# A scan whose output is computed with features on partitions

**Profiler page.** How to read it: one execution, slowest core, us unless ns; L and a number is a source line. 1 busy time by engine, 2 the same in 40 slices (tenths; PEclk the granted TensorE clock), 3 DMA queues, 4 the chain that set the end, 5 groups by cost and what they waited for, 6 DMA issues and landing times.

```text
span 562.6 us, 8079 instructions
## 1 busy us (share of the span) xinstructions
PE 445.1 (79%) x2099; PEld 299.6 (53%) x2099; DVE 295.6 (53%) x945; ACT 214.7 (38%) x575; POOL 240.6 (43%) x222
## 2 busy tenths in 40 slices
PE   0886979798999969999988999994694069999830
PEld 0344648554477664457657545783533057776620
DVE  5574854668954558895364697424362014444210
ACT  0465525345752535484442658232120012222200
POOL 3002442220253624765460478671477605554520
PEclk9996959779899968979995997995589569999975
DMA  8235431144000210000100010010002937788826
GB/s 272 91 119 183 171 111 47 37 138 165 23 1 32 76 38 5 4 22 1 39 1 0 2 26 2 0 40 0 1 4 50 304 98 186 209 223 222 227 56 130
DMA packets 37091, 47.22 MB, mean 84 GB/s; under 512 B 10199, under 2 KB 32004, under 8 KB 36576
## 3 DMA queue, kind: packets, MB, share of 16 engines
q1 hardware_dynamic: 28432, 42.38, 24.2%
q0 software_dynamic: 8624, 4.43, 4.9%
HBM read 29.07 MB, written 36.16 MB: 116 GB/s over the span
## 4 chain that ended last, share of the span: by engine, by line
PE 28%; POOL 20%; issue 20%; DVE 13%; SPq 8%; DMA 4%; ACT 4%; POOLq 1%; DVEq 0%; ACTq 0%
POOL expert_rows L635 9%; PE bank L1397 4%; PE bank L1386 4%; POOL state L659 3%; SPq L458 3%; PE bank L1551 3%; POOL xdec L647 2%; POOL y_off L654 2%; POOL rstd L602 2%; PE bank L1359 2%; DVE stats L937 2%; PE bank L1405 2%; PE bank L1698 2%; PE bank L1568 2%; SPq L561 1%
## 5 line engine op out<-in xcount | busy, mean ns | idle before, releaser
L635 POOL DMA_INDIRECT expert_rows<-xf,slot_i x96 | 99.5, 1037 | 28.2 <-issue 27.6
L985 DVE SCALAR_TENSOR_TENSOR conv<-raw,conv_w_s,conv 128x512 f32<-128x512 f32 x60 | 44.8, 750 | 20.6 <-ACT conv L759 19.1
L647 POOL TENSOR_TENSOR xdec<-xdt,e_end 128x512 f32<-128x512 f32 x16 | 19.7, 1230 | 67.8 <-DVE xdt L1035 38.8
L1397 PE MATMUL bank<-xnt,w_in_s 128*128 128x512 f32 x80 | 44.5, 701 | 0.9 <-ACT xnt L740 0.9
L600 POOL TENSOR_SCALAR var_eps<-mv 128x4 f32<-128x4 f32 x16 | 4.9, 304 | 94.2 <-DVE mv L940 94.2
L654 POOL TENSOR_TENSOR y_off<-y_off,zs 128x512 f32<-128x512 f32 x16 | 23.4, 1464 | 44.8 <-DVE y_off L1103 44.7
L807 ACT ACTIVATE m_s<-bank,cum 128x128 f32<-128x128 f32 x128 | 34.9, 398 | 19.8 <-PE bank L1463 19.8
L910 ACT ACTIVATE xdec<-bank 128x256 f32<-128x256 f32 x28 | 10.8, 384 | 65.0 <-PE bank L1686 64.1
L1502 PE MATMUL bank<-xdt,m_s 128*128 128x64 f32 x256 | 32.5, 283 | 2.0 <-DVE m_s L1107 2.0
L1502 PEld LDWEIGHTS bank<-xdt,m_s 128*128 128x128 f32 x256 | 32.2, 202 | 2.5 <-DVE m_s L1107 2.2
L700 POOL DMA_INDIRECT out<-zs,tab_s x13 | 20.1, 1546 | 30.2 <-DVE zs L1341 21.3
(11 more groups left out here) (198 smaller groups left out, 1020.5 us busy)
## 6 DMA issues: line engine op xcount, KB each, us to landing
expert_rows<-blank SPq DMA_DIRECT2D x13, 642.0 KB, 4.0
m_s<-w_main SPq DMA_DIRECT2D x16, 496.0 KB
y_off<-expert_rows SPq DMA_DIRECT2D x22, 160.5 KB, 2.5
raw<-w_main SPq DMA_DIRECT2D x6, 496.0 KB
conv<-w_main SPq DMA_DIRECT2D x6, 496.0 KB, 3.9
x_s<-x SPq DMA_DIRECT2D x4, 512.0 KB, 3.6
second_sum<-blank SPq DMA_DIRECT2D x4, 512.0 KB, 4.6
out<-o_s SPq DMA_DIRECT2D x4, 512.0 KB, 3.0
```

The costliest lines, as they stand in the source:

```text
L635: pool.indirect_dma_start(out=rows_dram, out_offset=bass.IndirectOffsetOnAxis(ap=slot_i[:, b, t, k:k + 1], axis=0), in_=xf[:, b, t, :], in ...
L647: pool.tensor_tensor(per_head(xdec[:, t, :]), per_head(xdt[:, t, :]), heads(e_end[:, t, :]), ALU.mult).then_inc(s_xdec.sem, 1)
L985: dve.scalar_tensor_tensor(out=conv[:, c, :], in0=raw[:, c, j:j + GROUP], scalar=conv_w_s[:, c, j:j + 1], in1=conv[:, c, :], op0=ALU.mult, ...
L1397: ins = pe.matmul(DD[c % 2][:], w_in_s[:, k, INNER + c * P:INNER + (c + 1) * P], xnt[:, k, :], start=(k == 0), stop=(k == KD - 1))
```

**Old kernel.**

| | us |
|---|---|
| median of 3 runs (lowest, highest) | 563.76 (558.31, 564.81) |
| the profiled execution's own time | 564.42 |
| its span | 562.6 |
| PE busy, all | 445.1 (79%) |
| DVE busy, all | 295.6 (53%) |
| POOL busy, all | 240.6 (43%) |
| ACT busy, all | 214.7 (38%) |
| 240 to 270 (most of the scan of group 2): PE / DVE / ACT / POOL | 27.92 / 20.59 / 18.98 / 18.17 of 30 |

**Task.**

```python
CHUNK, NHEADS, HEADDIM, D_STATE, D_INNER = 64, 8, 64, 64, 512
zxbcdt = xn @ in_proj_w.T            # z, xBC, dt
# xBC: causal convolution over 4 tokens, silu, then split
xs = xBC[..., :D_INNER]; Bm = xBC[..., D_INNER:D_INNER + D_STATE]; Cm = xBC[..., D_INNER + D_STATE:]
dt = softplus(dt + dt_bias); A = -exp(A_log)
X, A = xs * dt, dt * A               # per head, cut into chunks
Y_diag = einsum('bcln,bcsn,bhcls,bcshp->bclhp', Cq, Bq, exp(segsum(A)), X)
states = einsum('bcln,bhcl,bclhp->bchpn', Bq, exp(A_cum[..., -1:] - A_cum), X)
# prev: the state before each chunk, by a recurrence over chunks
Y_off = einsum('bcln,bchpn,bhcl->bclhp', Cq, prev, exp(A_cum))
y = Y_diag + Y_off + D_skip * xs
yg = y * silu(z)
yg = yg * rsqrt(mean(yg ** 2, -1) + eps) * norm_w
x = x + yg @ out_proj_w.T
```

**Change tried.** The scan's output is computed with features on the partitions and tokens on the columns. Each head product has the 64 columns of the scaled input as weights and the decay matrix as the moving operand; even heads write partitions 0 to 63 of a bank, odd heads 64 to 127. The off-chunk term becomes eight products per tile in the same places, of the state and of C scaled by the exponential of the cumulated decay (ScalarE makes the exponential from the rows that TensorE broadcasts, VectorE multiplies). The skip term is scaled by ScalarE from the convolution's output and added by VectorE. The gate z is projected with features on the partitions. The gated output is used as weights of the output projection as it is. Its squares are summed over four blocks by VectorE and over partitions by TensorE. VectorE reads the transposed input from PSUM, ahead of the scan.

```diff
--- before
+++ after
+        square = over(xl, 0, [P, 2, INNER // P, P])
+        sq_sum = over(xl_t, 0, [P, TILES, P])
+        c_dec = sb("c_dec", [STATE, 2, HEADS, P])
+        y_t = sb("y_t", [P, INNER // P, GROUP])
...
+        def of_tile(rows, t):
+            return rows[:, :, t * P:(t + 1) * P]
+        def by_chunk(ap):
+            return ap.rearrange("p (c l) -> p c l", l=P)
+        sumsq = C[0][:, 508:512]
...
                     pool.wait_ge(s_ysum.sem, s_ysum.of(g, t + 1))
-                    pool.wait_ge(s_z.sem, s_z.of(g, t + 1))
-                    pool.tensor_tensor(yg[:, t, :], yg[:, t, :], zs[:, t, :], ALU.mult).then_inc(s_yg.sem, 1)
+                    pool.wait_ge(s_z.sem, s_z.of(g))
+                    pool.tensor_tensor(of_tile(y_t, t), of_tile(y_t, t), of_tile(zs, t), ALU.mult).then_inc(s_yg.sem, 1)
...
                 scatter(g - 1, range(done, done + TOP))
-                pool.wait_ge(s_sumsq.sem, s_sumsq.of(g))
-                inverse_root(2, sumsq[:], 1.0 / INNER, g, t_var, t_rstd, 1)
+                pool.wait_ge(t_var.sem, t_var.of(g, 1))
+                pool.tensor_tensor(rstd[:, 2, :], var_eps[:, 2, :], minus_half[:], ALU.pow).then_inc(t_rstd.sem, 1)
                 pool.wait_ge(t_mv.sem, t_mv.of(g, TILES))
...
             def gate_z(g):
-                for t in range(TILES):
-                    act.wait_ge(m_z.sem, m_z.of(g, t + 1))
-                    act.activation(zs[:, t, :], DD[t % 2][:], ACT.Silu).then_inc(s_z.sem, 1)
+                for c in range(INNER // P):
+                    act.wait_ge(m_z.sem, m_z.of(g, c + 1))
+                    act.activation(zs[:, c, :], DD[c % 2][:], ACT.Silu).then_inc(s_z.sem, 1)
...
+            def skip(g):
+                for c in range(INNER // P):
+                    act.wait_ge(s_conv.sem, s_conv.of(g, c + 1))
+                    if g and c == 0:
+                        act.wait_ge(s_ysum.sem, s_ysum.of(g - 1))
+                    act.activation(skipped[:, c, :], conv[:, c, :], ACT.Identity,
+                                   scale=skip_w_s[:, c:c + 1]).then_inc(s_skip.sem, 1)
+
             def small_exp(g):
...
             def token_major(g):
-                for t in range(TILES):
-                    act.wait_ge(t_x.sem, t_x.of(g, t + 1))
-                    if g and t == 0:
-                        act.wait_ge(s_xdt.sem, s_xdt.of(g - 1))
-                    act.activation(xs[:, t, :], DD[t % 2][:], ACT.Copy).then_inc(s_xs.sem, 1)
                 act.wait_ge(t_b.sem, t_b.of(g))
...
                     conv_act(g, c)
+                skip(g)
                 token_major(g)
...
                 act.wait_ge(m_cum.sem, m_cum.of(g))
-                act.activation(e_cum[:].rearrange(flat), cum[:].rearrange(flat), ACT.Exp).then_inc(s_ecum.sem, 1)
                 act.activation(e_end[:].rearrange(flat), to_end[:].rearrange(flat), ACT.Exp).then_inc(s_ecum.sem, 1)
...
                 for t in range(TILES):
+                    if t >= 2:
+                        act.wait_ge(m_off.sem, m_off.of(g, t - 1))
+                    elif g and t == 0:
+                        act.wait_ge(m_off.sem, m_off.of(g - 1))
                     for half in range(2):
                         act.wait_ge(m_rows.sem, m_rows.of(g, 2 * t + half + 1))
+                        some = slice(half * (HEADS // 2), (half + 1) * (HEADS // 2))
+                        act.activation(c_dec[:, t % 2, some, :], DD[half][0:STATE, :].rearrange("p (h l) -> p h l", l=P),
+                                       ACT.Exp).then_inc(s_grow.sem, 1)
                         for j in range(HEADS // 2):
...
                 for t in range(TILES):
-                    act.wait_ge(t_yg.sem, t_yg.of(g, t + 1))
+                    act.wait_ge(s_yg.sem, s_yg.of(g, t + 1))
                     if t >= 2:
-                        act.wait_ge(m_out.sem, m_out.of(g, t - 1))
-                    act.activation(yg_t[:, t % 2].rearrange("p k c -> p (k c)"), B[t % 2][:], ACT.Copy).then_inc(s_ygt.sem, 1)
-                    act.wait_ge(s_yg.sem, s_yg.of(g, t + 1))
-                    if g or t:
-                        act.wait_ge(s_sumsq.sem, s_sumsq.of(g, t))
-                    act.activation(square[:], yg[:, t, :], ACT.Square, accum_out=sumsq[:, t:t + 1]).then_inc(s_sumsq.sem, 1)
+                        act.wait_ge(s_sqsum.sem, s_sqsum.of(g, t - 1))
+                    act.activation(square[:, t % 2], of_tile(y_t, t), ACT.Square).then_inc(s_square.sem, 1)
                     if f is not None and t < 2:
...
                 if f is not None:
+                    skip(f)
                     conv_act(f, 4)
...
             def inputs(g):
-                for t in range(TILES):
-                    dve.wait_ge(s_xs.sem, s_xs.of(g, t + 1))
+                dve.wait_ge(s_dt.sem, s_dt.of(g, 1))
+                for t in range(TILES):
+                    dve.wait_ge(t_x.sem, t_x.of(g, t + 1))
                     if g and t == 0:
                         dve.wait_ge(s_xdec.sem, s_xdec.of(g - 1))
-                    dve.tensor_tensor(per_head(xdt[:, t, :]), per_head(xs[:, t, :]), heads(dt[:, t, :]),
+                        dve.wait_ge(m_y.sem, m_y.of(g - 1))
+                    dve.tensor_tensor(per_head(xdt[:, t, :]), per_head(DD[t % 2][:]), heads(dt[:, t, :]),
                                       ALU.mult).then_inc(s_xdt.sem, 1)
...
                                       ALU.mult).then_inc(s_wout.sem, 1)
-                for c in range(INNER // P):
-                    dve.tensor_scalar(skip_diag[:, c, :], ident, skip_w_s[:, c:c + 1], None, ALU.mult).then_inc(s_diag.sem, 1)
                 dve.tensor_copy(lt_b[:], lt).then_inc(s_small.sem, 1)
...
                 dt_after(g)
+                inputs(g)
                 scan_in(g)
...
                 dve.wait_ge(s_gm.sem, s_gm.of(g))
-                inputs(g)
-
-                def add_inter(t):
+                dve.wait_ge(c_moved.sem, c_moved.of(g))
+
+                def add_skip(t):
                     dve.wait_ge(m_y.sem, m_y.of(g, t + 1))
-                    dve.wait_ge(s_yoff.sem, s_yoff.of(g, t + 1))
-                    dve.tensor_tensor(yg[:, t, :], B[t % 2][:], y_off[:, t, :], ALU.add).then_inc(s_ysum.sem, 1)
-
-                for t in range(TILES):
+                    if t == 0:
+                        dve.wait_ge(s_skip.sem, s_skip.of(g))
+                    if g and t == 0:
+                        dve.wait_ge(m_out.sem, m_out.of(g - 1))
+                        dve.wait_ge(s_square.sem, s_square.of(g - 1))
+                    dve.tensor_tensor(of_tile(y_t, t), by_chunk(B[t % 2][:]), of_tile(skipped, t), ALU.add).then_inc(s_ysum.sem, 1)
+
+                for t in range(TILES):
+                    dve.wait_ge(s_grow.sem, s_grow.of(g, 2 * t + 2))
+                    dve.tensor_tensor(c_dec[:, t % 2], c_dec[:, t % 2],
+                                      c_t[:, t * P:(t + 1) * P].unsqueeze(1).to_broadcast([STATE, HEADS, P]),
+                                      ALU.mult).then_inc(s_cdec.sem, 1)
                     dve.wait_ge(s_decay.sem, s_decay.of(g, 2 * t + 2))
...
                     dve.tensor_tensor(state[:, t + 1, :], C[1][0:STATE, :], state[:, t + 1, :], ALU.add).then_inc(s_state.sem, 1)
-                    dve.wait_ge(m_off.sem, m_off.of(g, t + 1))
-                    if t == 0:
-                        dve.wait_ge(s_ecum.sem, s_ecum.of(g))
-                    if g and t == 0:
-                        dve.wait_ge(t_yg.sem, t_yg.of(g - 1))
-                    if g and t == 0:
-                        dve.wait_ge(s_sumsq.sem, s_sumsq.of(g - 1))
-                    dve.tensor_tensor(per_head(y_off[:, t, :]), per_head(A[t % 2][:]),
-                                      heads(e_cum[:, t, :]), ALU.mult).then_inc(s_yoff.sem, 1)
                     if t:
-                        add_inter(t - 1)
+                        add_skip(t - 1)
...
                         (first_norm, first_apply, second_apply)[t](1)
-                add_inter(TILES - 1)
+                add_skip(TILES - 1)
+
+            def sum_squares(g):
+                for t in range(TILES):
+                    dve.wait_ge(s_square.sem, s_square.of(g, t + 1))
+                    dve.tensor_reduce(sq_sum[:, t, :], square[:, t % 2].rearrange("p c l -> p l c"), AX.X,
+                                      ALU.add).then_inc(s_sqsum.sem, 1)
             def block_out(g):
+                dve.wait_ge(m_sumsq.sem, m_sumsq.of(g))
+                dve.tensor_scalar(var_eps[:, 2, :], sumsq, 1.0 / INNER, EPS, ALU.mult, ALU.add).then_inc(t_var.sem, 1)
                 dve.wait_ge(t_rstd.sem, t_rstd.of(g, 1))
...
                     halo(f)
+                sum_squares(g)
+                if f is not None:
                     conv_taps(f, 0)
...
                     shared_mult(g, 2)
+                    inputs(f)
                     scan_in(f)
...
-            def project_z(g, tiles=range(TILES)):
+            def project_z(g):
```

(140 more changed lines are left out.)

6 lines of the change are left out of this document (removed).

**After the run.** New time over old: 1.0186, so slower.

| | us |
|---|---|
| changed kernel, median of 4 (lowest, highest) | 572.26 (568.86, 573.06) |
| kernel before, in the same comparison, median of 4 | 561.03 (557.92, 564.81) |
| ratio after / before, 95% interval | 1.0186 (1.0096 to 1.0275) |
| the changed kernel measured a second time, median of 4; before beside it | 571.05; 563.57 |
| ratio of that second comparison | 1.0146 (1.008 to 1.0212) |

A forecast was written before the change was run, and what follows sets the result against it. With the column halves overlapping, ScalarE was taken to set the scan's pace. Scans -20, group 0 -3, later start and tail together +10 gave -13 us, from 563.8 to about 551 us, range 537 to 568.

The forecast's parts named there:

- the saving in the scans: Scans of the four groups: 26 to 28 us instead of 32.5, about 5 us off each, -20 us in all.
- Overlap of the column halves: TensorE's scan products: heads on opposite column halves overlap, old 4.2 us per tile become about 2.1; likely, 7 in 10.
- ScalarE then sets the pace, 5 us off each scan: Scan, once halves overlap: ScalarE needs 4.6 us per tile; four tiles 18 us, plus some 8 us of start.
- Group 0: In group 0, moving the scaled inputs ahead fills a 4.5 us wait of VectorE, -3 us; its scan also loses about 5.
- VectorE reads the transposed input, +1.5 us per group: Before the scan: VectorE reads the transposed input itself, after placement, costing +1.5 us for three groups.
- The tail, +2 us for three groups: Tail: VectorE's reductions of squares precede two rounds of 2.33 us of taps, the variance follows them; +2 us, three groups.
- The strongest way to the other side: Halves don't overlap, scan keeps its length, only later start and tail remain, less group 0's gain: about 571 us.

**Why the prediction was wrong.**

The forecast was 551 us, 2% faster; the kernel takes 571 to 572 us, 1.5 to 1.9% more than before. An outcome within 2% had been given 0.35.

**The main cause of the measured loss is the tail between the last head product and the residual update.** It grew from 11.3, 12.5, 12.0 and 11.0 us in the four groups to 14.9, 14.9, 14.9 and 13.7 us, 11.6 us in all, and everything behind it moved along. In three of the four groups the reason is VectorE's program order: four reductions of the squares, which wait twice for ScalarE (2.04 and 2.36 us in group 2), stand ahead of both rounds of convolution taps (4.56 us), and the variance stands behind the taps, though its sums are there 2.3 us earlier. With only that order changed (two reductions, taps, two reductions, taps) the tails of these groups were 12.7 us each and the kernel took 560.7 us, 0.998 of the kernel before. That run shows that mending the order is enough to undo the loss; why its median gained 10 to 12 us where the tails gave 6.7 is open.

**The step of the prediction that failed is the saving in the scans, priced apart from their start.** The forecast took 20 us off four scans and 3 us more off group 0, and gave back 4.5 us for the start and 6 us for the tail of three groups. Measured between the second profile of the changed kernel and the one before, the scans gave 16.7 us, the rest of group 0 0.3 us, the starts cost 12.7 us and the tails 11.6. Of the 20 us by which the sum was off, 8 are the starts, 6 the tails, 3 the scans and 3 group 0. In groups 1 to 3 start and scan together took 35.6, 35.6 and 33.5 us before and 36.0, 36.0 and 32.9 after: nothing was won where 10.5 us were forecast.

- **Overlap of the column halves** (taken as 7 in 10): right in kind, nearly so in size. The forecast had 4.2 us per tile shrink to 2.1 (a halving); sixteen records take 1.09 us at full clock, so both kinds together 2.2, but the overlap itself is a factor of 1.45. The products went from 76.2 to 44.3 us. With the heads ordered so that neighbours share a half, they took 63.5 us, so the overlap alone is 19 us.
- **ScalarE then sets the pace, 5 us off each scan**: this failed, though the scans did shrink by 3.8 to 4.8 us and ScalarE's work per tile came out at the forecast 4.6 us. What shortened them is mostly that VectorE's scaling of the input, 4.19 us, had moved from the scan into its start. With ScalarE copying the transposed input and VectorE scaling it in the scan, the start fell from 7.3 to 3.1 us and the scans took 32.3, 32.7 and 27.7 us, against 32.6, 32.5 and 30.3 before the change: the rest of the change, its lighter products included, gave 2.6 us in group 3 and next to nothing in groups 1 and 2.
- **Group 0**, whose wait for the copy of C now covers the scaling, gained 4.5 us in all, where the forecast had 8 (3 for that wait, 5 for its scan).
- **VectorE reads the transposed input, +1.5 us per group**: mis-sized, it is 4.2 to 4.3 (2.8 in one group of the first profile). TensorE's later transposes wait 2.64 us in group 2 for VectorE, which comes to them after the placement. Where the same wait stood but the clock stayed full, as in the run with the heads in another order, that start took 5.5 us instead of 7.3.
- **TensorE's clock**: not in the forecast at all. In group 2 the granted clock was at its lower level (0.50, 1.2 GHz of 2.4) for 17 us, up to 265, against 7 us before the change. The idle time of 2.64 us doesn't explain that by itself: in the run with the heads in another order the same wait was followed by 5.8 us at full clock, and in the kernel before the clock fell at 245.7 us with no wait of TensorE over 0.75 us in the 9 us ahead of it. The mean from the last slot computation to the last head product was 0.77 over 36.4 us, against 0.90 over 35.6 us before. In full-clock time that is 28.0 against 32.0 us: a saving of 4 us is there and isn't seen. Without overlap the same stretch took 37.0 us at 0.86, 31.8 us of full clock: TensorE's 4 us more of work cost 0.6 us. In group 1 the changed kernel took 35.1 us at 0.81 in one profile and 36.2 us at 0.76 in the other, with the same instructions. Cutting VectorE's multiplication by C to an eighth and issuing the row products two tiles ahead left the scans of groups 1 to 3 within 1.4 us of where they were, so neither sets them. That the clock is what swallows most of the saving fits these runs, but no run held the clock still, and where VectorE scaled in the scan TensorE waited instead; it is argued, not shown.
- **The tail, +2 us for three groups**: the mechanism was forecast rightly, taps ahead of the variance. It was mis-sized: 2.5 to 3.6 us there, and in group 3, which has no taps, 2.6 us where none was counted. There POOL's last gates ended 5.0 us behind the last head product instead of 2.1, and the root stood behind the six scatters that follow them. With the heads in another order and with the multiplication by C cut to an eighth these gates ended 2.1 and 3.2 us behind it, and that tail was 10.7 and 11.9 us.

The Trainium skill, "TensorE: Matmul & The Clock Gate", section "Why this matters for your kernels", says that products with few output partitions, each in its own column group, run concurrently; these runs agree, with 1.09 against 1.58 us for sixteen records of 64 columns of weights.

The strongest way to the other side was put at 571 us, which is the time measured, but by luck: it needed the halves not to overlap, and they do; its start was too short and its tail too, and the scans that it kept had shrunk.

**What to carry to other kernels.**

When work is taken from the busiest engine, price the stretch between two fixed events, not the stage: here the scan lost 4 us and its start gained 4. An instruction put ahead of others in an in-order engine costs its waits as well as its duration, and what stands behind it is late by both; where a short result (a variance, a root) gates the next stage, look at what its engine has queued in front of it. When a layout change disappoints, try the order of the instructions before giving up the layout: that was worth some 10 us here, close to 2%.

**What the runs showed of the hardware.**

- Float32 products with 64 output partitions and 128 moving columns overlap if neighbours write different halves: 68 ns per record (1.09 us / 16) against 99 ns (1.58 / 16) in the same half, a factor of 1.45 and not 2. The old form, 128 x 128 weights with 64 moving columns, took 119 ns.
- TensorE can have less to do and get it done no sooner: over the same stretch of group 2 the mean granted clock was 0.90 over 35.6 us before the change and 0.77 over 36.4 us after it.
- VectorE's multiplication by C took 1.22 us while POOL computed nothing beside it and 2.10 us beside two of POOL's operations. The timeline of the changed kernel:

```profile
257.24 1.22 DVE L1126 TENSOR_TENSOR c_dec<-c_dec,c_t 64x1024 f32<-64x1024 f32 x1 [2.01 <-ACT c_dec L817]
...
261.10 1.04 POOL L664 TENSOR_TENSOR state<-state,e_tot 64x512 f32<-64x512 f32 x1 [3.90 <-DVE state L1134]
261.17 2.10 DVE L1126 TENSOR_TENSOR c_dec<-c_dec,c_t 64x1024 f32<-64x1024 f32 x1 [0.15 <-ACT c_dec L817]
...
262.10 2.07 POOL L652 TENSOR_TENSOR xdec<-xdt,to_end 128x512 f32<-128x512 f32 x1
```

The Trainium skill, "SBUF — State Buffer", section "Terms", says that the two engines arbitrate for one port pair, held for a whole instruction; the trace agrees. From the end of POOL's first operation (262.14) to the end of VectorE's (263.27) are 1.13 us, near its 1.22 us alone, and from there to the end of POOL's second (264.17) 0.90 us, near the 1.03 us that the same operation took at 256.16 with nothing beside it on VectorE.
